# Last block of each image in a selective scan: step 7's product with C and its fold on VectorE, the second half's sums step by step in a bank of their own

**Profile.** One profiled execution on the slowest core, in us unless ns is written; L12 is line 12 of the kernel. 1 busy time (PEld: TensorE's weight loads), 2 busy tenths in 40 slices (PEclk: granted clock), 3 DMA queues, 4 the chain that ended last, 5 costly groups with the idle time before them and its releaser, 6 DMA issues. The chain is left out here.

```text
span 6572.9 us, 109905 instructions
## 1 busy us (share of the span) xinstructions
PE 5901.9 (90%) x30544; PEld 2211.5 (34%) x30544; DVE 4736.9 (72%) x6592; ACT 3535.5 (54%) x4150; POOL 4854.7 (74%) x2377
## 2 busy tenths in 40 slices
PE   8999998787899999878799999987879999998786
PEld 2222222454322222245532222224543222222454
DVE  6777773787777777378677777737877777773786
ACT  4555555454465655545446565654544656565453
POOL 2888886698188888569818888857982888885798
PEclk8999999898799999989889999998988999999898
DMA  0000000000000000000000000000000000000000
GB/s 29 0 0 0 0 0 0 1 0 0 26 0 0 0 0 0 0 1 0 0 26 0 0 0 0 0 0 1 0 5 21 0 0 0 0 0 0 1 0 13
DMA packets 7118, 21.81 MB, mean 3 GB/s; under 512 B 2593, under 2 KB 2721, under 8 KB 6817
## 3 DMA queue, kind: packets, MB, share of 16 engines
q1 hardware_dynamic: 6944, 19.62, 0.8%
HBM read 10.96 MB, written 8.39 MB: 3 GB/s over the span
## 5 line engine op out<-in xcount | busy, mean ns | idle before, releaser
L1041 DVE TENSOR_REDUCE arena<-ps 128x1 f32<-128x512 f32 x4096 | 2655.4, 687 | 823.2 <-PE ps L400 794.8
L820 ACT ACTIVATE arena<-ps 128x1024 f32<-128x1024 f32 x2048 | 2044.7, 1024 | 1275.5 <-PE ps L410 1269.5
L1273 POOL TENSOR_TENSOR arena<-arena 128x1024 f32<-128x1024 f32 x640 | 1507.7, 2356 | 563.3 <-PE ps L428 354.9
L1277 POOL TENSOR_TENSOR arena<-arena 128x1024 f32<-128x1024 f32 x640 | 1509.1, 2358 | 98.0 <-ACT arena L820 57.2
L400 PE MATMUL ps<-arena 96*128 (+1 forms) x4096 | 1494.0, 396 | 31.3 <-DVE arena L1041 26.5
L425 PE MATMUL ps<-arena 128*32 128x512 f32 x8192 | 1492.7, 607 | 21.4 <-POOL arena L1277 20.3
L428 PE MATMUL ps<-arena,cst 128*32 128x512 f32 x2816 | 1475.0, 607 | 0.0
L410 PE MATMUL ps<-arena 98*128 (+1 forms) x4096 | 1218.5, 384 | 124.4 <-ACT arena L820 124.4
L1315 POOL TENSOR_TENSOR arena<-arena 128x1024 f32<-128x1024 f32 x448 | 848.3, 1915 | 196.7 <-DVE ps L1167 190.7
L400 PEld LDWEIGHTS ps<-arena 96*128 (+1 forms) x4096 | 396.4, 97 | 1550.6 <-DVE arena L1041 989.6
L921 ACT ACTIVATE ps<-ps 128x1024 f32<-128x1024 f32 x448 | 431.2, 1006 | 667.5 <-PE ps L622 667.2
(11 more groups left out here) (122 smaller groups left out, 4955.9 us busy)
## 6 DMA issues: line engine op xcount, KB each, us to landing
x<-x_in SPq DMA_DIRECT2D x16, 512.0 KB, 7.8
out<-arena SPq DMA_DIRECT2D x16, 512.0 KB, 7.4
arena<-arena SPq DMA_DIRECT2D x256, 1.0 KB
cst<-consts_in SPq DMA_DIRECT2D x1, 2320.5 KB, 9.0
arena<-raw_in SPq DMA_DIRECT2D x1, 192.0 KB, 9.0
```

What stands on the lines that cost most here:

```text
L820: nc.scalar.activation(p32[:, u % NB, :], src, ACT.Exp, scale=SCALE).then_inc(s_p32, 1)
L1041: nc.vector.tensor_reduce(mx[:, m:m + 1], ps[:, bank, :], AX.X, ALU.max).then_inc(s_red, 1)
L1273: nc.gpsimd.tensor_tensor(acc[:, g % 2, :], p32[:, u % NB, :], p32[:, (u + 1) % NB, :], ALU.add).then_inc(s_pair, 1)
L1277: nc.gpsimd.tensor_tensor(acc[:, g % 2, :], acc[:, g % 2, :], p32[:, (u + 2) % NB, :], ALU.add).then_inc(s_acc, 1)
```

**Starting point.**

| | before |
|---|---|
| measured, median of 3 | 6572.1 us (6569.32 to 6582.32) |
| the profiled execution's own time | 6574.71 us |
| its span in the profile | 6572.9 us |
| mean granted TensorE clock | 0.942 of full speed |
| busy: TensorE, weight loads, VectorE, ScalarE, GpSimd | 90%, 34%, 72%, 54%, 74% |

**Computes.**

```python
dA = exp(dt[..., None] * A)                       # (n, l, e, state)
dBx = dt[..., None] * Bm[:, :, None, :] * xc[..., None]
def step(h, inp):
    a, b, c = inp
    h = a * h + b
    return h, sum(h * c[:, None, :], axis=-1)     # product with C, sum over the 16 states
_, ys = scan(step, h0, (dA, dBx, Cm))             # 8 steps, here t = 0 to 7
ym = (ys.transpose(1, 0, 2) + D * xc) * silu(z)   # D term and gate
out = einsum('nld,ed->nle', ym, out_proj_w)
...
mu, var = mean and variance of out over each group of the whole image
xp = silu((out - mu) / sqrt(var + EPS) * gn_w + gn_b)
return x + xp
```

**Change tried.** In the last block of an image, GpSimd does steps 1 to 6 only. VectorE, after its last state product, takes step 7's two products with C and the fold, ahead of the gate of half 0. The D term of half 1 goes into the bank `BB` in place of `YB`; it waits for the last read of B from that bank and no longer for the gate. The sums of half 1 are made by step, 8 matmuls of 128 columns for each, where each step waits for its own fold; steps 4 and 5 stand ahead of `turn_y` of half 0, steps 6 and 7 behind it. GpSimd makes up the counts of the semaphores at the end.

```diff
+        def y_bank(half, last):
+            return BB if half and last else YB
...
-                def direct(S, par, half):
+                def direct(S, par, half, last=False):
                     M = M0 + S
-                    pe.wait_ge(s_gate, 3 + 2 * M + half)
+                    bank = y_bank(half, last)
+                    if bank == YB:
+                        pe.wait_ge(s_gate, 3 + 2 * M + half)
+                    else:
+                        pe.wait_ge(s_dbx, START + M * 14 + 14)
...
+                def sum_last(S, par, t):
+                    M = M0 + S
+                    if t < L - 1:
+                        pe.wait_ge(s_fold, 7 * M + t)
+                    else:
+                        pe.wait_ge(s_fold7, b + 1)
+                    of = H[:, slot(t, par), :].rearrange("p (q n e) -> p q n e", q=RB, n=ST_N)
+                    to = ps[:, y_bank(1, True), 128 * (t % 4):128 * (t % 4) + 128].rearrange("p (q e) -> p q e", q=RB)
+                    for n in range(FOLDED):
+                        mm = nc.tensor.matmul(to, w("ident"), of[:, :, n, :], start=False,
+                                              stop=(t == L - 1 and n == FOLDED - 1))
+                    if t == L - 1:
+                        mm.then_inc(s_sum, 1)
...
                 mblocks(pe, scan_block)
-                direct(NM - 1, 1, 1)
+                direct(NM - 1, 1, 1, True)
+                for t in (4, 5):
+                    sum_last(NM - 1, 1, t)
                 turn_y(NM - 1, 0, False)
-                sum_4567(NM - 1, 1, 0, FOLDED)
+                for t in (6, 7):
+                    sum_last(NM - 1, 1, t)
                 turn_y(NM - 1, 1, False)
                 out_project(NM - 1, False)
...
+                def times_c_last(S, par, pair):
+                    dve.wait_ge(s_mul, START + (M0 + S) * 14 + 2 * (L - 2) + pair + 1)
+                    of = rows_n_e(states(L - 1, par, pair))
+                    nc.vector.tensor_tensor(of, of, over_e(csb[:, par, :], L - 1, pair), ALU.mult).then_inc(s_hc7, 1)
+                def fold_last(par):
+                    dve.wait_ge(s_hc7, 2 * b + 2)
+                    half = H[:, slot(L - 1, par), :].rearrange("p (q k x) -> p q k x", q=RB, k=2)
+                    nc.vector.tensor_tensor(half[:, :, 0, :], half[:, :, 0, :], half[:, :, 1, :], ALU.add).then_inc(s_fold7, 1)
...
                 mblocks(dve, scan_block)
+                for pair in range(2):
+                    times_c_last(NM - 1, 1, pair)
+                fold_last(1)
                 gate(NM - 1, 1, 0)
-                gate(NM - 1, 1, 1)
+                gate(NM - 1, 1, 1, True)
...
                 def scan_block(S, par, first, last):
                     direct(S, par)
-                    for t in STEPS:
+                    for t in STEPS[:-1] if last else STEPS:
                         times_c(S, par, t, 0)
                         times_c(S, par, t, 1)
...
+                    if last:
+                        pool.wait_ge(s_fold7, b + 1)
+                        pool.wait_ge(s_fold, 7 * (M0 + S) + 6)
+                        pool.sem_inc(s_hc, 2)
+                        pool.sem_inc(s_fold, 1)
```

More of the change, by code:

```diff
@@ L225, in build @@
         s_prod, s_cb, s_ucb, s_gate = sems("prod cb ucb gate")
+        s_hc7, s_fold7 = sems("hc7 fold7")
         s_gmm, s_gmu, s_gsq, s_gvv, s_gln, s_grs, s_gsc2, s_gsc, s_gxp, s_fin = sems("gmm gmu gsq gvv gln grs gsc2 gsc gxp fin")
@@ L634, in direct @@
                     for t in range(4):
-                        nc.tensor.matmul(ps[:, YB, 128 * t:128 * t + 128],
+                        nc.tensor.matmul(ps[:, bank, 128 * t:128 * t + 128],
                                          xcT[:, par, TC * half + 128 * t:TC * half + 128 * t + 128], w("D"),
@@ L638, in direct @@
                     at = 384 if half else 0
-                    nc.tensor.matmul(ps[:, YB, at:at + 128], w("ident"), ucb[:, par, 128 * half:128 * half + 128],
+                    nc.tensor.matmul(ps[:, bank, at:at + 128], w("ident"), ucb[:, par, 128 * half:128 * half + 128],
                                      start=False, stop=False)
@@ L1186, in dots, with gate @@
                                             ALU.add).then_inc(s_cb, 1)
-                def gate(S, par, n):
+                def times_c_last(S, par, pair):
[6 more added lines that the diff above has]
+                    nc.vector.tensor_tensor(half[:, :, 0, :], half[:, :, 0, :], half[:, :, 1, :], ALU.add).then_inc(s_fold7, 1)
+                def gate(S, par, n, last=False):
                     M = M0 + S
@@ L1191, in gate @@
                     dve.wait_ge(s_bw, len(BACK) * M + n + 1)
-                    nc.vector.tensor_tensor(ymc[:, TC * n:TC * n + TC], ps[:, YB, :], gates_of(S)[:, TC * n:TC * n + TC],
+                    nc.vector.tensor_tensor(ymc[:, TC * n:TC * n + TC], ps[:, y_bank(n, last), :], gates_of(S)[:, TC * n:TC * n + TC],
                                             ALU.mult).then_inc(s_gate, 1)
```

**Predicted.** TensorE was taken as the limit after the change: half 1's sums end at 6534.8 + 8.9 + 0.6 = 6544.3 us, not 6550.24. At 6 to 7 us per image, four images save 24 to 28 us: 6547 us, range 6541 to 6556.

**Outcome.** Run time stayed within half a per cent, down by 0.45%.

| | before | after |
|---|---|---|
| measured, median of 6 | 6572.2 us (6567.79 to 6582.32) | 6545.64 us (6535.17 to 6549.41) |
| ratio | | 0.9955, interval 0.9943 to 0.9968 |
| the profiled execution's own time | 6574.71 us | 6535.17 us |
| its span in the profile | 6572.9 us | 6533.4 us |
| mean granted TensorE clock | 0.942 | 0.945 |

The account below looks back on a forecast made before the run.

Parts of the forecast that it names:

- The wait for GpSimd: End of an image's scan: TensorE's 6.01 us wait for GpSimd's step 7 goes, as VectorE takes that step.
- TensorE as the new limit: End of an image's scan: TensorE runs from D term (ends about 6534.8 us) through sums and transpose without a wait.
- The length of the sums: Half 1's sums: 64 instructions at 0.139 us, 8.9 us, ending with the 0.6 us transpose at 6544.3 us.
- 6 to 7 us forecast: Gain for each image: 6 us, up to 7 if one step's sums come faster than the D term.
- The clock: Rival in half 1's sums: half clock, 17.8 us, time 6584 us; no own chance, any slower result 0.02.
- VectorE and GpSimd side by side: Step 7: three VectorE instructions of about 1.21 us; mutual SBUF slowing must cost over 4 us before TensorE feels it.

**Why the prediction was right in its time and wrong in its credit.**

**The main cause.** The change makes the kernel 26.6 us faster (6572.2 to 6545.64 us), and it is the summing step by step that does it: with that part alone, GpSimd keeping step 7 and the sums in their old bank, the kernel took 6544.98 us. In the kernel before, TensorE stood idle for 6.01 us until step 7 was folded and then had all four steps' sums to do, 8.78 us. Step by step, with GpSimd keeping step 7, it does steps 4 to 6 within that time and has 2.05 us left behind the last fold.

**The wait for GpSimd.** The prediction had the wait of 6.01 us go because GpSimd is done after step 6 and VectorE takes step 7. That is the step that failed: it gave the gain to the move. With the move alone, the sums whole and in their old bank, the kernel took 6567.07 us, a ratio of 0.9991 with an interval up to 1.0001. TensorE no longer waited for GpSimd then, but 4.73 us for VectorE's gate, which stood behind the new work. In the whole change the move is worth nothing that could be seen: 6545.64 us with it, 6544.79 us when GpSimd kept step 7 in the otherwise same kernel. It paid only where the sums stayed whole and had a bank of their own: that kernel took 6558.07 us, 15.0 us less than the kernel before and 13 us more than the one with the sums step by step alone. The prediction's own numbers held the answer. They let TensorE end step 6's sums 16 x 0.139 = 2.2 us before 6544.3 us, at about 6542.1 us; GpSimd, in the kernel before, ended step 7 at 6541.41 us, early enough without help. In the kernel with the sums step by step alone, TensorE waited 0.44 us for it in the last image.

**TensorE as the new limit.** The prediction said that TensorE goes straight from the D term through the sums, without a wait. In the last two images of the changed kernel it does, and the chain of waits of the last one (start and length in us, engine, line, count; L645 is the D term, L649 its last matmul, L690 the sums, L703 the transpose) runs through TensorE alone:

```profile
6501.65 0.95 PE ps L645 x8
6502.60 0.22 PE ps L649 x2
6502.82 3.57 PE ps L690 x32
6506.39 0.44 PE ps L703 x4
6506.83 3.59 PE ps L690 x32
```

In the first two images it stood idle for 0.14 and 0.10 us ahead of the transpose of half 0 (steps 0 to 3), which waits for VectorE's gate. In the first one the gate (L1231) ends at 1619.94 us, as late as the sums of steps 4 and 5 at 1619.93 us (timeline of the changed kernel):

```profile
1616.19 3.74 PE L690 MATMUL ps<-arena,cst 128*128 128x128 f32 x32
...
1619.26 0.68 DVE L1231 TENSOR_TENSOR arena<-ps,arena 128x512 f32<-128x512 f32 x1
...
1620.07 0.65 PE L703 MATMUL ps<-cst,arena 128*128 128x128 f32 x4
```

**The length of the sums.** The prediction said: 64 instructions of 128 columns at 0.139 us, 8.9 us, or less. Measured were 2 x 3.74 = 7.48 us, 0.117 us each, so the term was 1.4 us too large. The 0.139 us was the length of the D term's row, 1.11 us, divided by its 8 instructions; but the next row of TensorE in the kernel before starts only 0.95 us behind that row's start (6533.68 us), which is 0.119 us each (timeline of the kernel before):

```profile
6534.63 0.39 PE L639 MATMUL ps<-arena,cst 128*128 128x128 f32 x2
```

The stretch from the last exponential to the last sum became 7.2 us shorter on the mean of four images (22.3 to 15.1), a little above the 6 to 7 us forecast; by the medians the gain was 6.6 us for each image.

**The clock.** The strongest way to no gain was a clock falling to half in the longer run of matmuls. It stayed at 1.00 of full speed in both halves of the sums. It was the kernel before that paid for the clock: its sums began at 0.50 after the idle 6 us and took 8.78 us, where the same sums took 7.07 us when they ran at 1.00, in the kernel that had VectorE's step 7 alone. That kernel paid at another place: its D term ran at 0.50 after a wait of 4.73 us.

**VectorE and GpSimd side by side.** The prediction said: three VectorE instructions of about 1.21 us, from a row with one input in PSUM; a slowing of over 4 us would be needed before TensorE felt it. In the last image they took 2.02, 2.93 and 3.26 us, and with them GpSimd's product and fold of step 6 rose to 2.89 and 3.22 us. VectorE's part ended 4.5 us later than 3.63 us of work would have, so this term was mis-sized. The gate of half 0 was done at 6505.50 us, 0.7 us ahead of the transpose that waits for it at 6506.23; in the first two images it was the gate that the transpose waited for, by 0.14 and 0.10 us. The bound was about right, and it was used up. That a slowing of 4.5 us cost so little was luck: the prediction had named the slowing and put nothing in its sum for it, and there was no slack for more.

**The bank.** The prediction gave it no price. With the sums step by step it made no difference (6544.98 us without it, 6544.79 with it). With VectorE's step 7 and whole sums it did: 6567.07 us without and 6558.07 us with it, for it takes the gate, which VectorE delays, from in front of the D term. VectorE's step 7 and the sums step by step in the old bank were not tried together, and the bank was not tried alone.

**What to carry to other kernels.**

Where an engine waits for the last of several parts and then works on all of them, first let it work on each part as it comes; after that, making the last part come sooner wins only what wait is then left. Before work is moved to a faster engine, ask whether the waiting engine would be done with the rest well before the slow one ends: here, once the sums went step by step, TensorE was done only 0.44 us before GpSimd, so the move could add next to nothing. With the sums left whole it won 15.0 us of 6573 where the D term had its own bank, and 6.0 us, hardly to be told from none, where the D term had to wait for the gate behind the new work. When a change has several parts, run each alone before crediting one.

**What the runs showed of the hardware that was not expected.**

VectorE's and GpSimd's instructions took turns, each stopped for as long as the other ran, when both read two inputs from SBUF. These are single instructions of the changed kernel in order of time, from its timeline of one engine at a time:

```profile
6495.76 1.91 POOL L1357 TENSOR_TENSOR arena<-arena 128x1024 f32<-128x1024 f32 x1 [0.83 <-DVE arena L1195]
...
6496.73 2.02 DVE L1219 TENSOR_TENSOR arena<-arena 128x1024 f32<-128x1024 f32 x1
...
6497.63 2.89 POOL L1357 TENSOR_TENSOR arena<-arena 128x1024 f32<-128x1024 f32 x1
...
6498.68 2.93 DVE L1219 TENSOR_TENSOR arena<-arena 128x1024 f32<-128x1024 f32 x1
...
6501.64 3.26 DVE L1225 TENSOR_TENSOR arena<-arena 128x1024 f32<-128x1024 f32 x1
```

The first GpSimd instruction, which had begun alone, took its usual 1.91 us and ended at 6497.67. VectorE's, begun at 6496.73, ended at 6498.75, 1.08 us after that; GpSimd's next ended at 6500.52, 1.77 us after VectorE's; and so on, each close to its own time alone behind the other's end. VectorE's instructions with one input in PSUM kept about 1.2 us each beside the same GpSimd work, and GpSimd its 1.9: earlier in the block two of VectorE's state additions (L1204) took 2.34 us wholly within two of GpSimd's products.

```profile
6488.73 3.78 POOL L1357 TENSOR_TENSOR arena<-arena 128x1024 f32<-128x1024 f32 x2 [1.17 <-DVE ps L1195]
...
6489.69 2.34 DVE L1204 TENSOR_TENSOR arena<-ps,arena 128x1024 f32<-128x1024 f32 x2
```

This agrees with the Trainium skill, page "SBUF — State Buffer", section "SBUF: two separate sides": of a VectorE operation with two SBUF inputs and a GpSimd operation that reads SBUF, the one that starts first has a shared pair of ports for its whole instruction, and the other is blocked. Three VectorE instructions so cost 8.2 us and not the 3.6 us that a row with a PSUM input suggests.
